# Retention stage: scores and outputs of four heads in strips of the array, and its steps at fixed places in rounds of two halves

## What was changed

Scores: `qb` and its copies go. For each block m of four heads and each head r, one matmul takes 32 rows of transposed k and of transposed q; head r of the four blocks shares a bank. Outputs: they are computed transposed, 32 partitions per head and 128 token columns per block, in a bank `oS`; the product with the state has R as its weights. v and R are padded with zeros from 17 to 32 columns. ScalarE copies `oS` to SBUF and four transposes bring it back to tokens on partitions, where the steps behind it are as before. Order: each half round has a fixed list of steps, and a tile takes step s in half round 2t + RET_AT[s]; several steps are split (the masks from the scores, the norm of the output from its matmuls, the transposes from the projection).

```diff
             return todo
 
+        RET_EVEN = ("combine", "qkT", "rms2", "fc1", "rmsT", "na", "o")
+        RET_ODD = ("nb", "qkvg", "rms", "rms2T", "scores", "mask", "oT", "oR", "fc2", "ow", "u")
+        RET_AT = {"combine": 0, "na": 0, "nb": 1, "rms": 1, "u": 1, "rmsT": 2, "qkvg": 3, "qkT": 4,
+                  "scores": 5, "mask": 5, "o": 6, "oR": 7, "oT": 9, "ow": 9, "rms2": 10, "rms2T": 11, "fc1": 12, "fc2": 13}
+
         def ret_order(si):
-            todo, begun = [], set()
-
-            def tile(t):
-                todo.append(("combine", si - 1, t))
-                todo.append(("na", si, t))
-                yield
-                todo.append(("nb", si, t))
-                for step in ("rms", "rmsT", "qkvg", "qkT", "scores", "o", "proj", "rms2", "rms2T", "fc1", "fc2"):
-                    todo.append((step, t))
-                    yield
-                yield from after(todo, si, t, begun)
-
-            pipeline([tile(t) for t in range(NT)], 14, 2, True)
+            todo, begun, end = [], set(), Steps()
+            for n in range(2 * NT + 12):
+                for step in (RET_ODD if n % 2 else RET_EVEN):
+                    t = (n - RET_AT[step]) // 2
+                    if 0 <= t < NT:
+                        todo.append({"nb": (step, si, t), "na": (step, si, t), "combine": (step, si - 1, t)}.get(step, (step, t)))
+                end.step()
+                if n % 2 and 0 <= n - 13 < 2 * NT:
+                    end.live.append(after(todo, si, (n - 13) // 2, begun))
+            end.drain()
             return todo
...
         M1.qk = [W(1024) for _ in range(2)]
-        M1.va = [W(16, 17) for _ in range(2)]
+        M1.va = [W(16, 32) for _ in range(2)]
         M1.gate = [W(256) for _ in range(3)]
         M1.r1, M1.r2 = W(512), W(512)
         M1.qT = [W(8, 128) for _ in range(2)]
         M1.ss = [W(4, 128) for _ in range(4)]
-        M1.R, M1.t1 = W(4, 4, 17), W(4, 4, 17)
         M1.o2 = [W(256) for _ in range(2)]
         M1.den = W(3, 16)
         M1.oT = W(2, 128)
         M1.aT = [W(8, 128) for _ in range(2)]
         flat = ering[:, 2:4, :].rearrange("p a b -> p (a b)")
-        M1.qb = flat[:, 0:2048].rearrange("p (m r n) -> p m r n", m=4, r=4)
+        M1.R, M1.t1 = shaped(flat[:, 1024:1536], (4, 4, 32)), shaped(flat[:, 1536:1808], (16, 17))
+        M1.oS = [flat[:, i * 512:i * 512 + 512] for i in range(2)]
         M1.o1 = flat[:, 2048:2304].rearrange("p (a b) -> p a b", a=16)
...
                 elif s[0] == "scores":
+                    for r in range(4):
+                        ps.take(pe, "score", t, r)
+                    pe.wait_ge(A, "qkT", t, 1)
                     for m in range(4):
-                        b = ps.take(pe, "score", t, m)
-                        pe.wait_ge(A, "qkT", t, 1)
-                        pe.mm(b, m_.qT[t % 2][:, 4 + m, :], m_.qb[:, m, :, :].rearrange("p r n -> p (r n)"), True, True)
-                        pe.then_inc(PE, "score", t, m)
+                        for r in range(4):
+                            rows = slice(32 * r, 32 * r + 32)
+                            pe.mm(ps.of("score", t, r).ap[:, cols(m)], m_.qT[t % 2][rows, 4 + m, :], m_.qT[t % 2][rows, m, :],
+                                  True, True)
+                    pe.then_inc(PE, "score", t)
                 elif s[0] == "o":
-                    b, first = ps.take(pe, "o", t), True
-                    if t % 4 > 0:
+                    b, fresh = ps.take(pe, "oS", t), t % 4 == 0
+                    if not fresh:
                         pe.wait_ge(V, "R", t - 1)
                         for m in range(4):
-                            pe.mm(b[:, m * 68:m * 68 + 68], m_.qT[t % 2][:, m, :],
-                                  m_.R[:, m, :, :].rearrange("p r d -> p (r d)"), first, False)
-                            first = False
+                            pe.mm(b[:, cols(m)], m_.R[:, m, :, :].rearrange("p r d -> p (r d)"), m_.qT[t % 2][:, m, :],
+                                  m == 0, False)
                     pe.wait_ge(A, "va", t)
+                    for r in range(4):
+                        pe.wait_ge(V, "ss", t, r)
                     for m in range(4):
-                        pe.wait_ge(V, "ss", t, m)
                         for r in range(4):
-                            h = 4 * m + r
-                            pe.mm(b[:, h * 17:h * 17 + 17], m_.ss[m][:, r, :], m_.va[t % 2][:, h, :], first, True)
-                            first = False
-                        pe.then_inc(PE, "o", t, m)
+                            pe.mm(b[32 * r:32 * r + 32, cols(m)], m_.va[t % 2][:, 4 * m + r, :], m_.ss[r][:, m, :], fresh, True)
+                    pe.then_inc(PE, "oS", t)
                     if t % 4 < 3:
                         b = ps.take(pe, "kv", t)
                         for m in range(4):
                             pe.mm(b[:, m * 68:m * 68 + 68], m_.qk[t % 2][:, 512 + m * 128:640 + m * 128],
-                                  m_.va[t % 2][:, 4 * m:4 * m + 4, :].rearrange("p h d -> p (h d)"), True, True)
+                                  m_.va[t % 2][:, 4 * m:4 * m + 4, 0:17], True, True)
                         pe.then_inc(PE)
                     pe.mark("kv", t)
-                elif s[0] == "proj":
+                elif s[0] == "oR":
+                    b = ps.take(pe, "o", t)
+                    pe.wait_ge(A, "oS", t)
+                    for m in range(4):
+                        pe.tr(b[:, cols(m)], m_.oS[t % 2][:, cols(m)], ident)
+                    pe.then_inc(PE, "o", t)
+                elif s[0] == "oT":
                     b = ps.take(pe, "oT", t)
                     pe.wait_ge(V, "o2", t)
                     for c in range(2):
                         pe.tr(b[:, cols(c)], m_.o2[t % 2][:, cols(c)], ident)
                     pe.then_inc(PE, "oT", t)
+                elif s[0] == "ow":
                     b = ps.take(pe, "ow", t)
                     pe.wait_ge(A, "oT", t)
...
                 elif s[0] == "qkT":
                     if t >= 2:
-                        a.wait_ge(PE, "o", t - 2, 3)
+                        a.wait_ge(PE, "oS", t - 2)
                     for g in range(2):
                         b = ps.of("qkT", t, g)
                         a.wait_ge(PE, "qkT", t, g)
                         a.act(m_.qT[t % 2][:, 4 * g:4 * g + 4, :], b.ap.rearrange("p (j n) -> p j n", j=4), ACT.Copy)
                         a.then_inc(A)
-                        if g == 0:
-                            if t:
-                                a.wait_ge(PE, "score", t - 1, 3)
-                            else:
-                                a.wait_ge(G, "qb", si)
-                            for r in range(4):
-                                rs = slice(32 * r, 32 * r + 32)
-                                a.act(m_.qb[rs, :, r, :], b.ap[rs, :].rearrange("p (m n) -> p m n", m=4), ACT.Copy)
-                                a.then_inc(A)
                         a.mark("qkT", t, g)
                         a.frees(b)
                 elif s[0] == "o":
+                    b = ps.of("oS", t)
+                    a.wait_ge(PE, "oS", t)
+                    if t >= 2:
+                        a.wait_ge(PE, "o", t - 2)
+                    a.act(m_.oS[t % 2], b.ap, ACT.Copy).then_inc(A, "oS", t).frees(b)
+                elif s[0] == "oR":
                     a.wait_ge(V, "var", t)
                     a.act(m_.den[:, 0, :], m_.den[:, 2, :], ACT.Sqrt, bias=epsc[:, 0:1], scale=1.0 / 16)
                     a.then_inc(A, "sd2", t)
-                elif s[0] == "proj":
+                elif s[0] == "oT":
...
             for qk in m_.qk:
                 v.memset(qk, 0.0).then_inc(V)
+            v.memset(m_.R, 0.0).then_inc(V)
+            for va in m_.va:
+                v.memset(va, 0.0).then_inc(V)
+            v.wait_ge(V)
             for va in m_.va:
                 v.memset(va[:, :, 16:17], 1.0).then_inc(V, "ones", si)
-            t1f, Rf = (a.rearrange("p a b d -> p a (b d)") for a in (m_.t1, m_.R))
-            cos, sin, Gf = wts["ret_cos"], wts["ret_sin"], wts["ret_Gx"]
+            t1f, Rf = m_.t1, m_.R.rearrange("p a b d -> p (a b) d")[:, :, 0:17]
+            cos, sin, Gf = wts["ret_cos"], wts["ret_sin"], wts["ret_Gx"].rearrange("p a (b d) -> p (a b) d", d=17)
             den, o1 = m_.den, m_.o1
             for s in order[si]:
                 v_step(v, s)
                 t = s[-1]
-                if s[0] == "rmsT":
+                if s[0] == "u":
                     v_rms(v, 0, t, m_.u[t % 6], H[:, t, :])
                     v.then_inc(V, "rms", t)
                 elif s[0] == "qkvg":
...
                         v.wait_ge(PE, "kv", t - 2)
                     v.tt(qk.rearrange("p (h d) -> p h d", d=32)[:, :, 0:16], m_.r1.rearrange("p (h d) -> p h d", d=16),
                          m_.r2.rearrange("p (h d) -> p h d", d=16), ALU.add).then_inc(V, "qk", t)
-                elif s[0] == "scores":
```

(24 more changed lines are left out.)

## The computation

```python
def _L0_attn_ref(x, ...):                     # H = 16 heads, Dh = 16
    residual = x
    h = rms(x, retn_norm_w)
    q, k, v, g = h @ q_w, h @ k_w * scaling, h @ v_w, h @ g_w
    ...                                       # heads split, q and k rotated by position
    qk = jnp.einsum('bhsd,bhtd->bhst', qr, kr) * mask     # causal decay mask
    denom = jnp.clip(jnp.abs(jnp.sum(qk, axis=-1, keepdims=True)), 1.0, None)
    qk = qk / denom
    o = rms(jnp.einsum('bhst,bhtd->bhsd', qk, v_h))
    o = (silu(g) * o) @ out_w
    x = residual + o
    residual = x
    h = gelu(rms(x, final_norm_w) @ fc1_w + fc1_b)
    return residual + h @ fc2_w + fc2_b

x = x + 0.5 * _L0_ffn_ref(_layernorm(x), ...)  # experts, 32, 6 of them per token
x = x + _L0_attn_ref(_layernorm(x), ...)       # the retention stage
x = x + 0.5 * _L0_ffn_ref(_layernorm(x), ...)
...                                           # three more blocks of this shape
```

## Where the time went without the edit

| | before |
|---|---|
| time, median of 3 runs (lowest to highest) | 2249.84 us (2248.64 to 2251.02) |
| time of the profiled execution | 2254.26 us |
| its span | 2252.5 us |
| mean granted TensorE clock | 0.886 |
| PE busy | 1813.6 us (81%) |
| PEld busy (weight loads) | 1475.1 us (65%) |
| DVE busy | 1401.0 us (62%) |
| ACT busy | 1231.0 us (55%) |
| POOL busy | 976.1 us (43%) |

### Profiler output for the unedited kernel

How to read it: one execution, slowest core, us unless ns; L and a number is a source line. 1 busy time by engine, 2 the same in 40 slices (tenths; PEclk the granted TensorE clock), 3 DMA queues, 4 the chain that set the end, 5 groups by cost and what they waited for, 6 DMA issues and landing times. The chain is left out here.

```text
span 2252.5 us, 29678 instructions
## 1 busy us (share of the span) xinstructions
PE 1813.6 (81%) x10834; PEld 1475.1 (65%) x10834; DVE 1401.0 (62%) x3044; ACT 1231.0 (55%) x2439; POOL 976.1 (43%) x901
## 2 busy tenths in 40 slices
PE   5389848898659943667987899978999999998799
PEld 3178726677448841456966788756777777776688
DVE  5265544443445555766866766767877787776666
ACT  2057633455117730295178234378888888888443
POOL 2546652100436664103026221026877777778420
PEclk9699966888779975888989899999999999999799
DMA  9457520040237732000000201000000000000010
GB/s 340 184 186 246 198 78 28 8 150 1 88 104 249 253 128 68 19 1 1 1 1 1 84 13 46 1 19 10 20 29 20 19 21 27 20 10 12 35 47 31
DMA packets 95967, 157.45 MB, mean 70 GB/s; under 512 B 11717, under 2 KB 75333, under 8 KB 94661
## 3 DMA queue, kind: packets, MB, share of 16 engines
q1 hardware_dynamic: 86596, 130.27, 17.5%
q0 software_dynamic: 9216, 25.18, 3.5%
HBM read 112.42 MB, written 42.99 MB: 69 GB/s over the span
## 5 line engine op out<-in xcount | busy, mean ns | idle before, releaser
L78 PE MATMUL ps<-work_r 128*128 128x256 f32 (+2 forms) x1392 | 292.9, 303 | 25.9 <-POOL ering_r L90 19.6
L78 PE MATMUL ps<-H_r,wt_r 128*128 128x512 f32 (+1 forms) x732 | 290.7, 437 | 10.9 <-DVE wt_r L90 7.9
L86 ACT ACTIVATE work<-ps 128x512 f32<-128x512 f32 (+3 forms) x355 | 168.5, 496 | 196.6 <-PE ps L78 109.7
L78 PE MATMUL ps<-wt,work 128*128 128x256 f32 (+2 forms) x1144 | 242.6, 386 | 21.2 <-ACT work L86 13.7
L90 DVE TENSOR_TENSOR work<-work,ps 128x512 f32<-128x512 f32 (+4 forms) x314 | 177.6, 566 | 122.3 <-ACT work L86 64.5
L78 PEld LDWEIGHTS ps<-work_r 128*128 128x128 f32 (+1 forms) x1392 | 222.2, 188 | 45.6 <-DVE work L90 17.6
L78 PE MATMUL ps<-ering,work 128*64 128x128 f32 (+3 forms) x1728 | 198.3, 304 | 55.6 <-issue 27.0
L90 POOL TENSOR_TENSOR ering_r<-ering,work_r 128x512 fp32r<-128x512 f32 (+1 forms) x120 | 183.0, 1532 | 120.3 <-ACT work_r L86 119.7
L78 PEld LDWEIGHTS ps<-ering,work 128*64 128x64 f32 (+1 forms) x1728 | 152.8, 158 | 115.3 <-issue 58.8
L78 PEld LDWEIGHTS ps<-wt,work 128*128 128x128 f32 (+1 forms) x1144 | 181.7, 211 | 49.6 <-ACT work L86 17.0
L98 DVE SCALAR_TENSOR_TENSOR wt<-ps,wt 128x511 f32<-128x511 f32 (+2 forms) x234 | 174.4, 748 | 36.2 <-ACT wt L86 30.5
(11 more groups left out here) (220 smaller groups left out, 4310.8 us busy)
## 6 DMA issues: line engine op xcount, KB each, us to landing
ering<-in_moe_w SPq DMA_DIRECT2D x85, 624.0 KB, 4.2
work<-xe SPq DMA_DIRECT2D x64, 256.0 KB, 4.3
ye<-work SPq DMA_DIRECT2D x64, 256.0 KB, 2.4
xe<-early SPq DMA_DIRECT2D x2, 4096.0 KB, 23.9
wt<-in_ssd_wg SPq DMA_DIRECT2D x64, 128.0 KB, 2.2
ye<-early SPq DMA_DIRECT2D x1, 4096.0 KB
wt<-in_ssd_wg SPq DMA_DIRECT2D x8, 512.0 KB, 3.5
wt<-in_ret_fc SPq DMA_DIRECT2D x2, 1024.0 KB
```

Source lines behind the costliest of these rows:

```text
L78: self.last = self.e.matmul(o, l, r, start=start, stop=stop, skip_group_check=True)
L86: self.last = self.e.activation(o, a, f, **kw)
```

## Forecast, written ahead of the run

TensorE's in-order queue was taken to bound the retention stage. Savings of 2.3, 2.5 and 3 us made 7.8 per tile, 62 us over eight; a third given back left 42, so 2207 us, range 2170 to 2236.

## Timing with the edit

New time over old: 0.965, so faster.

| | before | after |
|---|---|---|
| median (lowest to highest), 8 runs each | 2246.78 us (2242.01 to 2251.02) | 2165.88 us (2163.23 to 2175.46) |
| ratio of after to before, 95% interval | | 0.965 [0.963, 0.967] |
| the profiled execution; its span | 2254.26; 2252.5 us | 2167.82; 2166.0 us |
| mean granted TensorE clock | 0.886 | 0.900 |
| PE busy | 1813.6 us (81%) | 1742.9 us (80%) |

The kernel became 81 us faster.

A forecast was written before the change was run, and what follows sets the result against it.

The forecast's parts named there:

- TensorE bounds the stage: Retention stage: TensorE's in-order queue sets the time, busy 78.9 of 100 us against VectorE's 48.2 and ScalarE's 42.9.
- Score strips: Retention scores: sixteen 32-row matmuls at about 1.3 us replace four zero-block matmuls at 3.60 us, saving 2.3 us per tile.
- Output strips: Retention outputs with state products: about 8 us per tile falls to 5.5, new transposes included, saving 2.5 us.
- The order, priced by one wait: Retention stage: TensorE's idle 5 us before a tile's transposes shrinks to 2, saving 3 us per tile.
- the scaling placed ahead of the combines: VectorE's queue in retention: step "u" moves ahead of six combines, so TensorE's idle 5 us becomes 2.
- A third given back: Whole sum: the eviction and transposes add a link and other waits lengthen, so 62 us saved becomes 42.
- The strongest other side: Retention rounds: two new 4 us waits in each of eight eat the 62 us; low clock, near 2260 us; slower 0.08.

## Afterwards

### Why the prediction was right in direction and too small

The forecast was 2207 us, 42 us faster; the kernel became 81 us faster, 2165.88 us. **The main cause is that both parts of the change shorten the retention stage, and that the fixed places do so by more than twice what the forecast gave them.** With the fixed places alone the kernel took 2209.7 us (37.6 us faster), with the strips alone 2220.8 (26.5 faster). The forecast, with its third taken off, had 16 us for the first and 26 for the second. In the traces the stage went from 292 us to 247 with the fixed places, to 261 with the strips and to 212 with both: 45 and 31 of the 80 us. The kernel as a whole gained 16.8 us beyond the sum of the two parts by the medians and about 12 by the ratios, with some 10 us of doubt; in the stage itself it was 4, and the rest is unexplained.

- *TensorE bounds the stage:* right. It was busy 225.8 of 292 us there before and 161.4 of 214 after. VectorE's 128 and 130 us show that nothing was moved to it.
- *Score strips, 2.3 us per tile:* right in mechanism and size. The group fell from 30.6 to 9.4 us, 2.65 per tile.
- *Output strips, 2.5 us per tile:* too small. The groups fell from 64.4 to 33.3 us, 3.9 per tile. The old cost was put at 8.0 us, and the new at 5.5 where it was 4.2. Nearly all of the miss is the transposes back: the forecast took eight instructions at 0.24 us, 1.9 per tile, but a transpose is one instruction in the trace, and the four of a tile cost 0.6.
- *The order, priced by one wait at 3 us per tile, 24 in all:* this is the step that failed first, a term mis-sized because it held one wait only. The fixed places alone took 45 us out of the stage (292 to 247): 25 us of idle time and 20 us of busy time. The forecast had no term for busy time that an order saves. The mean granted clock rose from 0.78 to 0.82 with it, and at the same count the first feed-forward matmuls went from 41.8 to 31.4 us and the 17-column output matmuls from 44.6 to 36.2, while the projections of q, k, v and g rose from 34.4 to 44.1.
- *Idle time alone* fell less in the whole change than these 24 us: from 66.2 to 52.6 us, 1.7 per tile. The first tiles still wait for gathers and combines; from 300 to 400 us TensorE was busy 66.6 of 100 us, from 400 to 480 us 78.9 of 80. The step said to save it, the scaling placed ahead of the combines, isn't shown to do so: put back behind them, the kernel's ratio to before was 0.9653, against 0.965. One trace of that run has the waits at 21.1 us instead of 12.4, which the time doesn't bear out.
- *A third given back, 20 us:* this failed next, on top of a term that was already too small. Measured from the kernel before, nothing was given back. The transposes back, the new link, waited for the eviction 1.0 us in the whole stage, because other tiles' work stands between.
- The terms, as they came out: 52.3 for the strips, 12.1 for matmuls that the change leaves as they are and 13.6 for idle time, 78.0 of the 80 us that the stage lost.
- *Strips do give back, in either order.* In the old order they took 52.4 us of busy time away and idle time rose by 21.5, 41% of it: the stage lost 31 us. In the new order (against the fixed places alone) they took 44.5 away, and idle time rose by 11.5, 26%: it lost 33. The share differs, what is left hardly does. That the forecast's 26 us for the strips meet the 26.5 measured is luck in part: it took too little work off (38 us instead of 52) and gave too little of it back (a third instead of 41%).
- *The strongest other side, new waits in both halves of a round:* not seen. From 400 to 460 us TensorE was busy 59.9 of 60 us after the change.

Why strips are cheap is shown in part. With the same matmuls issued one strip after another, the kernel took 2191.0 us; each strip instruction took 87 ns instead of 37 to 44. So neighbours in different strips overlap, and that is 24 of the 52 us; whether it is the matmuls or their weight loads that overlap isn't told apart. The Trainium skill, "TensorE: Matmul & The Clock Gate", Part 3, "Packing small matmuls — row/col tiling", has matmuls in different strips run at the same time and gives 3.07 times for four row strips with 512 columns; the runs here, with 128 columns, show 2.4 times for row strips (22.5 to 9.4 us) and 2.0 for column strips (22.2 to 11.2).

Which part of the order matters is open. By the ratios, the projection put back right behind its transposes cost about 6 us, the old sequence in the even halves about 13, norm and projection in their old half rounds about 5; none is clear of the change by its interval, and each is uncertain by 5 to 13 us. Their sum of 24 is about half of the 51 us between the strips in the old order and the change. By the length of the stage in single traces the same three cost 22, 18 and 10 us, which would be all of the 49 there. So whether the old order costs more than its parts, one wait put back being hidden by slack elsewhere, was only argued. The sequence of the odd halves wasn't tried alone but for the projection.

### What to carry to other kernels

When an engine's work shrinks by a quarter, ask what it will wait for then: in an unchanged in-order list the cheaper pieces turned 41% of their gain into new waits, in the rewritten list 26%. A new order can also save busy time at the same matmuls (20 us here, with a higher granted clock); so price an order by all waits of the stage and by what the same matmuls cost at the upper clock, not by one wait. Count the instructions of a new piece from the trace of the same kind of piece. Where heads are narrow, issue neighbouring matmuls to different strips; the inner loop must run over the strips.

### What the runs showed of the hardware

- The granted clock can fall while TensorE is busy without a break. With the fixed places and the old outputs it was 1.00 in the stretch before, 0.76 in a 5.6 us piece made of 17-column matmuls and 0.62 in the 512-column matmuls behind it, which took 5.4 us instead of 3.6, with no idle time from 400 to 499.7 us. Of five such pieces in that time four had a lower clock in them or in what stood right behind (0.62 to 0.73 there); behind the fifth (446.6 to 451.8 us) it stayed at 1.00. With the strips it stayed at 1.00 from 400 to 480 us. The Trainium skill, "TensorE: Matmul & The Clock Gate", Part 1, "What's actually happening", has the clock set by "how busy the PE has been recently". This trace doesn't bear that out by the busy time of the profile, which had no gap while the clock fell; no run here isolates the reason.
- Loop order within a group of strips moves 512 instructions from 20.6 to 44.7 us, at the same shapes. The mean length of one was 283 ns for the row strips both times, and for the column strips it even fell, from 330 to 299 ns. The mean of one instruction doesn't show what strips cost; the group's busy time does.
- A float32 matmul of the source stands as two instructions in these traces, a transpose as one: twelve transposes per tile before the change are 96 instructions in eight tiles, and the four new ones add 32.
